# Order of the DMA issues and of the statistics in a 128-image group norm, depthwise and mixing convolution kernel

## The edit

SP issues stack 0 (first half) ahead of image 3's first two quarters, which were ahead of it, and image 4 ahead of stack 1, which was in between its halves. The last two quarters of image 5 are issued at step 5, behind stack 2, instead of at step 0, and image 6 at steps 6 to 9 instead of 4 to 7 (at a given step SP first issues stacks, then stores, then loads); image 7 one step later. VectorE measures two pieces of image 3 at step 0, and does the mix table's scales while it would wait for image 0's group mean and deviation; ScalarE scales the mix table behind image 0's high parts. The warm-up has 31 matmuls instead of 28, of which 24 are ahead of image 1's means, 3 between means and variances, 4 behind. Means now come at the end of a conv and variances in the middle of the next (for image 3: means in the middle of conv 5, variances behind it). The scale and bias of image 2 are made at step 1 behind y_lo(1).

```diff
--- before.py
+++ after.py
@@ -78,12 +78,12 @@
 
 NORMALISED = [10, 10, 10, 12, 13, 15, 15, 17, 19, 20, 22, 24, 25, 25]
 NORM_AHEAD = 11
-MEASURED = [15, 15, 15, 18, 20, 22, 24, 25, 26, 27, 28, 29]
+MEASURED = [15, 17, 17, 19, 20, 22, 24, 25, 26, 27, 28, 29]
 STATS_AHEAD = 18
 LOAD_AHEAD = 22
 FIRST = 3
 LOADED = 5
-EARLY_LOADS = {5: [0, 0, 0, 0], 6: [4, 4, 6, 7], 7: [9, 10, 11, 12]}
+EARLY_LOADS = {5: [0, 0, 5, 5], 6: [6, 7, 8, 9], 7: [10, 11, 12, 13]}
 
 
 
@@ -93,8 +93,8 @@
 SCALAR_XN = (3, 4, 7, 8, 9)
 EARLY_Y = 2
 TAPS_AFTER = 1
-LATE_MEANS = (3, 4, 5)
-WARM_UP = 28
+SLIPPED = (3,)
+WARM_UP = (24, 3, 4)
 PIECES = [(0, 0), (1, 1), (2, 2), (3, 4)]
 QUARTERS = [(0, 0), (1, 1), (2, 2), (3, NCH - 1)]
 HALVES = [(0, 2), (3, NCH - 1)]
@@ -314,20 +314,19 @@
             for m in (1, 2):
                 for q in range(len(QUARTERS)):
                     load(m, q)
-            for q in range(2):
+            for copy in range(COPIES):
+                stack_first(0, copy, 0)
+            for q in (0, 1):
                 load(3, q)
             for copy in range(COPIES):
-                stack_first(0, copy, 0)
-            load(3, 2)
-            for copy in range(COPIES):
                 stack_first(0, copy, 1)
-            load(3, 3)
-            for copy in range(COPIES):
-                stack_first(1, copy, 0)
+            for q in (2, 3):
+                load(3, q)
             for q in range(len(QUARTERS)):
                 load(4, q)
-            for copy in range(COPIES):
-                stack_first(1, copy, 1)
+            for h in range(2):
+                for copy in range(COPIES):
+                    stack_first(1, copy, h)
             for t in range(T + STORE_LAG):
                 for m in range(2, B):
                     if t == normalised_step(m) + 1:
@@ -472,16 +471,16 @@
             nc.scalar.activation(stacked[:, 1, :, :].bitcast(F32).rearrange("p k n -> p (k n)"), nothing,
                                  ACT.Identity).then_inc(stack_zeroed[1], 1)
             act.wait_ge(stack_zeroed[1], 1)
-            act.wait_ge(y_scale_made, 1)
-            nc.scalar.activation(mix_rows, mix_rows, ACT.Identity, scale=mix_inv[:, 0:1]).then_inc(mix_scaled, 1)
-            act.wait_ge(mix_scaled, 1)
-            nc.scalar.activation(mix_w16[:, 0, :], mix_rows, ACT.Identity).then_inc(mix_scaled, 1)
             deviation(0)
             place_free(0)
             for t in range(NCH):
                 high_part(t)
                 if t in SCALAR_XN:
                     normalised_chunk(t).then_inc(second_xn_made, 1)
+            act.wait_ge(y_scale_made, 1)
+            nc.scalar.activation(mix_rows, mix_rows, ACT.Identity, scale=mix_inv[:, 0:1]).then_inc(mix_scaled, 1)
+            act.wait_ge(mix_scaled, 1)
+            nc.scalar.activation(mix_w16[:, 0, :], mix_rows, ACT.Identity).then_inc(mix_scaled, 1)
             deviation(1)
             place_free(1)
             for t in range(NCH, NCH + 3):
@@ -645,9 +644,11 @@
                 nc.vector.scalar_tensor_tensor(tap_part[:], tap_lo32[:], lo, tap_part[:],
                                                ALU.mult, ALU.add).then_inc(taps_made, 1)
 
-            def mix_scales():
+            def mix_largest():
                 link(nc.vector.tensor_reduce(mix_max[:, :], mix_rows, AX.X, ALU.max, apply_absolute_value=True))
                 link(nc.vector.tensor_scalar(mix_max[:, :], mix_max[:, :], 1e-30, None, ALU.max))
+
+            def mix_scales():
                 link(nc.vector.reciprocal(mix_inv[:, :], mix_max[:, :]))
                 nc.vector.scalar_tensor_tensor(y_scale[:, :], tap_max[:, TILES:TILES + 1], Y_SCALE, mix_max[:, :],
                                                ALU.mult, ALU.mult).then_inc(y_scale_made, 1)
@@ -665,10 +666,11 @@
                 if c == TAPS_AFTER:
                     tap_scales()
                     part_taps()
-                    mix_scales()
             channel_stats(0)
+            mix_largest()
             channel_gap(0)
             channel_spread(0)
+            mix_scales()
             scale_and_bias(0)
             dve.wait_ge(norm_ready, 1)
             for t in range(2):
@@ -687,7 +689,6 @@
             channel_gap(2)
             channel_spread(2)
             y_lo(0)
-            scale_and_bias(2)
 
             for t in range(T):
                 chain(t, 0)
@@ -699,6 +700,8 @@
                 chain(t, 2)
                 if t > 0:
                     y_lo(t)
+                if t == 1:
+                    scale_and_bias(2)
                 chain(t, 3)
             for t in range(mixed_by(T - 2), T):
                 add_residual(t)
@@ -716,7 +719,7 @@
                 wait(pe, y_lo_made, t + 1 - YR)
                 for k in range(PASSES):
                     if k == PASSES // 2:
-                        statistics(t)
+                        middle_statistics(t)
                     for j in range(TILES):
                         if j == TILES - 1:
                             off = (k // 3 - 1) * PITCH + k % 3 - 1
@@ -760,36 +763,39 @@
                                           spread[:, :], start=True, stop=True)
                 mm.then_inc(group_var_made, 1)
 
-            def warm_up():
+            def warm_up(n):
 
                 pe.wait_ge(stack_zeroed[ER - 1], ZEROED[ER - 1])
-                for k in range(WARM_UP):
+                for k in range(n):
                     nc.tensor.matmul(out_ps[0:96, 0, 0:TILES * 120], stacked[:, ER - 1, 0, 0:96],
                                      stacked[:, ER - 1, :, 0:120], start=True, stop=True)
 
-            def late_means(t):
-                for m in LATE_MEANS:
-                    if t == CHAIN_STEP[m] + 1:
+            def middle_statistics(t):
+                for m in range(2, B):
+                    if m in SLIPPED and t == CHAIN_STEP[m] + 2:
                         means(m)
-
-            def statistics(t):
-
+                    if m not in SLIPPED and t == (2 if m == 2 else CHAIN_STEP[m] + 2):
+                        variances(m)
+
+            def late_statistics(t):
                 for m in range(2, B):
-                    if m not in LATE_MEANS and t == (1 if m == 2 else CHAIN_STEP[m] + 1):
+                    if m not in SLIPPED and t == (1 if m == 2 else CHAIN_STEP[m] + 1):
                         means(m)
-                    if t == (2 if m == 2 else CHAIN_STEP[m] + 2):
+                    if m in SLIPPED and t == CHAIN_STEP[m] + 2:
                         variances(m)
 
             pe.wait_ge(tables_loaded, 16)
             means(0)
             variances(0)
-            warm_up()
+            warm_up(WARM_UP[0])
             means(1)
+            warm_up(WARM_UP[1])
             variances(1)
+            warm_up(WARM_UP[2])
             pe.wait_ge(weights_made, TILES)
             for t in range(T):
                 conv(t)
-                late_means(t)
+                late_statistics(t)
                 if t == MIX_LAG:
                     pe.wait_ge(mix_made, 1)
                 for i in range(mixed_by(t - 1), mixed_by(t)):
```

## The computation

```python
# x: (128, 128, 48, 48) f32; group norm over 32 groups of 4 channels, no affine part
x = x + conv(_gn(x))
# conv: depthwise on five blocks of channels, then 1x1 mixes
yc = _dwconv(xc, cen_tensor)                        # 32 channels, 3x3
yh = _dwconv(xh, dir_tensor[:, None, :])            # 24 channels, 5 taps along a row
yv = _dwconv(xv, dir_tensor[:, :, None])            # 24, down a column
yd1 = _dwconv(xd1, dir_tensor[:, :, None] * eye)    # 24, diagonal
yd2 = _dwconv(xd2, dir_tensor[:, :, None] * eye[:, ::-1])
out_cen = mix(cen2cen, yc) + mix(par2cen, yh + yv) + mix(dia2cen, yd1 + yd2)
od_cen = mix(cen2dir, yc)
out_dirs = [od_cen + mix(dir2dir, t) for t in (yh, yv, yd1, yd2)]
```

## Where the time went without the edit

| what | value |
|---|---|
| time, median of 3 runs | 229.81 us (228.79 to 231.53) |
| the profiled execution's own time | 230.32 us |
| its span on the slowest core (core 1) | 228.5 us |
| spans of all cores | 224.6 to 228.5 us |
| PE, DVE, ACT, POOL busy | 90%, 78%, 71%, 61% |
| first conv matmul | 22.06 us |
| DVE's four operations on the mix table (mix_scales) | 8.48 to 9.40 us |
| the norm's scale and bias of image 0 made | 13.98 us |
| mean DMA rate over the span | 298 GB/s |
| a quarter of an image, load | 240.0 KB (three of four), 432.0 KB (the last) |

### One profiled run, no edit

How to read it: one execution, slowest core, us unless ns; L and a number is a source line. 1 busy time by engine, 2 the same in 40 slices (tenths; PEclk the granted TensorE clock), 3 DMA queues, 4 the chain that set the end, 5 groups by cost and what they waited for, 6 DMA issues and landing times.

```text
span 228.5 us, 9684 instructions; the slowest of 8 cores (224.6 to 228.5 us)
## 1 busy us (share of the span) xinstructions
PE 205.6 (90%) x4124; PEld 164.7 (72%) x4124; DVE 177.6 (78%) x406; ACT 161.5 (71%) x254; POOL 139.7 (61%) x178
## 2 busy tenths in 40 slices
PE   0098889939999999999999999999999999999992
PEld 0054565626999878898689877796996899877880
DVE  3877799974789899979888969799898974645544
ACT  7353995996667888888978977878877888622230
POOL 9934789687824767768575849495757668530000
PEclk9999999997999999999999999999999999999999
DMA  6999789999997499999999999999999929496225
GB/s 154 262 300 335 262 202 348 366 391 368 330 327 263 161 332 270 402 284 400 339 378 310 396 314 367 332 334 367 323 389 348 367 100 361 159 340 251 89 96 191
DMA packets 30570, 68.02 MB, mean 298 GB/s; under 512 B 6976, under 2 KB 20416, under 8 KB 30528
## 3 DMA queue, kind: packets, MB, share of 16 engines
q1 hardware_dynamic: 23664, 54.34, 70.1%
q0 software_dynamic: 6720, 12.91, 16.0%
q10 hardware_dynamic: 144, 0.17, 0.2%
HBM read 19.05 MB, written 18.87 MB: 166 GB/s over the span
## 4 chain that ended last, share of the span: by engine, by line
PE 54%; DMA 22%; DVE 11%; SPq 7%; issue 2%; ACT 2%; POOL 1%; DVEq 0%; ACTq 0%
PE y_ps L727 37%; DMA images<-x 17%; PE out_ps L740 12%; DMA stacked<-split 5%; PE out_ps L767 4%; DVE piece_stats L526 3%; DVE images L620 2%; SPq L286 2%; DVE y_sb L613 2%; SPq L294 2%; SPq L308 1%; SPq L269 1%; ACT split L440 1%; DVE newton L558 1%; POOL split L381 1%
## 5 line engine op out<-in xcount | busy, mean ns | idle before, releaser
L727 PE MATMUL y_ps<-stacked,conv_w 128*32 128x480 f16 (+1 forms) x2880 | 176.6, 363 | 3.8 <-DMA stacked<-split 3.4
L727 PEld LDWEIGHTS y_ps<-stacked,conv_w 128*32 128x32 f16 x2880 | 124.8, 97 | 27.7 <-DMA stacked<-split 3.9
L381 POOL TENSOR_TENSOR split<-xn_piece,split 128x480 f16<-128x480 f32 (+1 forms) x75 | 76.8, 1035 | 51.7 <-ACT split L440 49.9
L456 ACT ACTIVATE y_sb<-y_ps,y_scale 128x480 f16<-128x480 f32 (+1 forms) x80 | 51.4, 643 | 44.6 <-PE y_ps L727 44.3
L740 PE MATMUL out_ps<-y_sb,mix_w 128*32 128x480 f16 (+1 forms) x960 | 80.4, 361 | 0.1
L613 DVE SCALAR_TENSOR_TENSOR y_sb<-y_ps,y_scale,y_sb 128x480 f16<-128x480 f32 (+1 forms) x80 | 54.8, 685 | 25.9 <-ACT y_sb L456 25.7
L440 ACT ACTIVATE split<-images,norm_bias,norm_scale 128x480 f16<-128x480 f32 (+1 forms) x80 | 60.2, 761 | 2.3 <-DVE norm_bias L568 2.3
L526 DVE BATCH_NORM_STATS2 piece_stats<-images 128x6 f32<-128x480 f32 (+1 forms) x80 | 49.3, 631 | 10.3 <-DMA images<-x 10.2
L434 ACT ACTIVATE xn_piece<-images,norm_bias,norm_scale 128x480 f32<-128x480 f32 (+1 forms) x71 | 54.0, 762 | 4.1 <-DVE norm_bias L568 3.9
L740 PEld LDWEIGHTS out_ps<-y_sb,mix_w 128*32 128x32 f16 x960 | 48.1, 97 | 7.9 <-DVE images L620 0.6
L620 DVE SCALAR_TENSOR_TENSOR images<-out_ps,images 128x480 f32<-128x480 f32 (+1 forms) x80 | 50.0, 628 | 0.0
(11 more groups left out here) (40 smaller groups left out, 48.1 us busy)
## 6 DMA issues: line engine op xcount, KB each, us to landing
stacked<-split SPq DMA_DIRECT2D x42, 299.8 KB, 5.0
stacked<-split POOLq DMA_DIRECT2D x84, 149.9 KB, 5.5
out<-images SPq DMA_DIRECT2D x49, 240.0 KB, 6.3
images<-x SPq DMA_DIRECT2D x48, 240.0 KB, 7.1
images<-x SPq DMA_DIRECT2D x16, 432.0 KB, 6.5
out<-images SPq DMA_DIRECT2D x15, 432.0 KB, 7.7
stacked<-split SPq DMA_DIRECT2D x6, 375.0 KB, 3.3
stacked<-split SPq DMA_DIRECT2D x6, 224.5 KB, 4.8
```

Source lines behind the costliest of these rows:

```text
L381: nc.gpsimd.tensor_tensor(rows(split[:, m % NR, 1, :], at, ROWS[c]), xn(t).rearrange("p (r w) -> p r w", w=HW), rows(split[:, m % NR, 0, : ...
L456: nc.scalar.activation(y_sb[:, t % YS, 0, 0:n], y_ps[:, t % YR, 0:n], ACT.Identity, scale=y_scale[:, 0:1]).then_inc(y_hi_made, 1)
L727: mm = nc.tensor.matmul(y_ps[WIDE * j:WIDE * (j + 1), t % YR, 0:ROWS[c] * HW], conv_w16[:, j, k, :], rows(stacked[:, m % ER, j, :], BASE + ...
```

## Forecast, written ahead of the run

It took TensorE to bound the kernel from piece 10 on: 3.4 (wait) + 1.7 (clock) + 2.0 (start) = 7.1 us, less about 1.7 us for a remaining wait or time given back, leaves 5.4 us: 224.4 us, range 221.8 to 228.2.

## Timing with the edit

Change in run time: +1.0%.

| | before | changed |
|---|---|---|
| median, the same 16 rounds | 230.1 us | 232.22 us |
| ratio changed / before, 95% interval | | 1.0101 (1.0071 to 1.013) |
| profiled execution, slowest core's span | 228.5 us | 230.0 us (core 6) |
| spans of all cores | 224.6 to 228.5 us | 227.6 to 230.0 us |

The forecast was 224.4 us with a range up to 228.2; the change made the kernel 1.0% slower.

What follows compares the result with a forecast made beforehand.

Steps and rivals of the forecast that it cites:

- a hole that image 4 would fill: At 24 to 27 us, DMA engines half idle; image 4, now ahead of stack 1, fills that, about 1.5 us more.
- Moving four quarter loads behind stack 2: Ahead of piece 10: 1,152 KB moved behind stack 2, at 379 GB/s worth 3.0 us of its landing.
- in about 7 us: Stack 2's landing time ahead of piece 10, 11.85 us before, was to fall to about 7 us.
- The wait for stack 2: TensorE's wait ahead of piece 10, idle through 48 to 51 us; removing it was to gain 3.4 us.
- The term for the start: From kernel start to piece 10: mix scales, warm-up and image 3's statistics changes bring TensorE there about 2 us earlier.
- the wait of 1.1 us for image 3's statistics: Ahead of piece 10: this 1.06 us wait was to go, as part of the 2.0 us earlier start.
- The 0.9 us of mix scales: At the kernel's start: the mix table's scales, 0.9 us, were to leave the path to image 0's norm.
- 1.7 us of low clock: Behind the wait at piece 10: clock 0.66 for 3 us, 0.89 for 6 us; gain 1.0 + 0.7 = 1.7 us.
- The forecast's way to a slower end: At 48 to 60 us: moved loads delay stack 3 or statistics, 5 us wait, 232 us; slower by over 1%: 0.06.

## Looking back

### Why the prediction was wrong

**The main cause.** The change issues image 4's four quarter loads (1,152 KB) ahead of stack 1, the DMA copies from which TensorE convolves image 1. Stack 1's first half then lands at 36.6 us instead of 31.0 (medians over the cores), 8.2 us behind its last issue instead of 3.3, and TensorE waits 3.7 us ahead of piece 5, the first piece of image 1. With these three copies put back ahead of image 4, and everything else of the change kept, piece 5 started at 32.8 us and the kernel took 228.3 us, 0.989 (0.9857 to 0.9922) of the time before; with the change as it was, 1.0101 (1.0071 to 1.013).

**The step that failed.** The prediction read a DMA share of 0.50 at 24 to 27 us as a hole that image 4 would fill for 1.5 us of profit, and never asked what would be queued behind image 4. Stack 1 is issued from 26.8 us on, when the loads in front of it have been issued for only 0 to 3 us. They fill the hole in share (0.57 to 0.92 in the median) and then carry on through 36 us, at 241 to 399 GB/s on core 6. A half-idle stretch just ahead of an urgent transfer isn't free. The three copies of the first half took a median of 7.2 us to land behind image 4, and 4.4 us ahead of it. The Trainium skill, DMA: Bandwidth & Descriptors, section Queues, rings and completion order, says that on each DMA engine the descriptors of SP's row are consumed in ring order; the 7.2 and 4.4 us agree with that.

**Stack 2 came earlier, and it earned nothing.** Moving four quarter loads behind stack 2 was to be worth 1,152 KB / 379 GB/s = 3.0 us. Stack 2 landed at 47.2 us instead of 50.2, but that the difference is 3.0 is luck: with the loads of images 5 and 6 put back ahead of it, the rest changed, it landed at 49.2, so the move is worth 2.0. It was also to land in about 7 us. SP's last copy took 5.0 us instead of 9.6, but GpSimd issues copies of stack 2 too, and those landed last on every core, in both kernels. The wait for stack 2, 2.6 us in the median, vanished. But TensorE comes to piece 10 only at 50.5 us, as late as before, since the same time has been spent at piece 5. The kernel with the loads put back took 1.0082 (1.0054 to 1.011) of the time before, no more than the changed one.

**The term for the start was too large.** TensorE was to reach piece 10 2 us earlier. With SP's order left as before and only the statistics, warm-up and scales changed, piece 5 did start 2.0 us earlier (32.8 against 34.8). But TensorE was free for piece 10 at 47.2 us against 47.5, 0.3 us earlier: the wait of 1.1 us for image 3's statistics came back as 0.7 us ahead of piece 6 and 0.8 us ahead of piece 8. The 0.9 us of mix scales taken out of VectorE's way gave nothing either. On some cores VectorE waited for image 0's load instead (0.9 us on core 0), and image 0's scale and bias were ready at 13.9 us, against 14.0 before. That kernel took 0.9943 (0.9918 to 0.9967). The loss comes from SP's part: alone it gave 1.0056 (1.0017 to 1.0095).

**What the prediction left out: a second limit behind the first.** It took TensorE as bound by nothing else once stack 2 was there. Up to piece 10 the two kernels are level (50.3 and 50.5 us); by piece 15 the changed one is 3.5 us behind, at the end 3.0. ScalarE has image 3's and 4's pieces (an f32 and an f16 part each, a new one every 0.68 us) between its y_hi, the f16 high parts of the convs' results, and in its program y_hi(6) stands ahead of image 3's first piece. Conv 6 ends at 43.1 us instead of 39.8, the wait and the low clock behind it both in it, so image 3's first high part starts at 44.5 us instead of 41.4. From there ScalarE is busy but for 0.4 us on core 6: y_hi(11) starts 3.4 us behind conv 11, image 5's spread (the value that its variances are made from) is late on VectorE, and TensorE waits 2.2 us for it in the middle of conv 13. Before, TensorE's own wait at piece 10 had let ScalarE catch up (0.6 us behind).

The run in which ScalarE left out the ten f32 parts of images 3 and 4 shows it: the wait at piece 5 stayed (3.4 us), that in piece 13 went to zero, pieces 13 to 15 took 4.8 us instead of 8.7, and the ratio was 0.993 (0.9899 to 0.996), 1.7% under the changed kernel. One distance tells the wait beforehand: from the start of ScalarE's first high part of image 3 to the start of piece 10. Over the single cores of all runs with ScalarE's full work, 8.4 us or more left at most 0.2 us of wait in piece 13, 7.1 to 8.1 us left 0.5 to 1.4, and 6.5 us or less left 1.9 to 2.2. It was 8.8 us before the change (median), 6.0 us with it, and 7.4 us with stack 1 put back, where 1.2 us of wait remained. So this limit also stands between the 228.3 us of that kernel and the 224.4 forecast; no run has both repairs. A sign of it stood in the trace before: on core 6, where stack 2 came earlier (piece 10 at 48.5 us), the distance was 7.2 us and TensorE already waited 1.4 us in piece 13.

**The clock.** The prediction took 1.7 us of low clock off and put none back. In the changed kernel both waits have a stretch at half clock behind them (0.51 at 39 to 42 us, 0.53 at 63 to 66 us on core 6). The 1.7 us were read from core 1; before the change only four cores of eight ran slow behind piece 10 (pieces 10 to 13 took 9.0 us there and 7.3 on the others). The Trainium skill, TensorE: Matmul & The Clock Gate, Part 1 on the clock gate, has two clock states, 1.2 and 2.4 GHz; the 0.51 and 0.53 agree with the lower of them, half of full speed.

**The forecast's way to a slower end** was 232 us, by a wait at a later place with the clock behind it, from the moved loads or VectorE's statistics waiting for them. The kernel took 232.2 us, but that is luck: with the loads back in their old place the wait in piece 13 was still 2.2 us, and the first new wait is at an earlier place, piece 5.

**A guess of ours that half fell.** We held that image 3's means, put into conv 5 behind the late stack, made ScalarE late and so the wait in piece 13. With the means back at the end of conv 4 that wait was still 2.2 us: on the slowest core the bias of image 3 was ready at 42.95 us, and ScalarE sat idle until conv 6 ended at 44.9. But the kernel took 1.0034 (1.0005 to 1.0064) instead of 1.0101, so the means' place does cost 0.7% behind a late stack 1, by piece 10 (49.2 us instead of 50.5).

**What stays open.** SP's part alone costs 0.6% and the rest alone gains 0.6%, yet together they cost 1.0%. That the gain of the rest is lost is shown: it lies ahead of piece 5, and with stack 1 late that piece starts at 36.6 us with the rest changed and at 36.9 without. What the changed kernel costs above SP's part alone looks like low clock. An estimate from the granted clocks and spans of all fast runs, (1 - clock) x span averaged over the cores, gives 2.6 us at low clock in the changed kernel, 2.1 with SP's part alone and 1.9 with the means moved back; the rest of the span is 226.1, 226.1 and 225.6 us. Why more cores drop their clock when image 3's means stand in conv 5 isn't settled.

### What to carry to other kernels

Before a transfer is moved ahead of another, look at what is issued behind it in the same program and how soon that is needed: low DMA share in a stretch says nothing about the time in which the moved bytes are still under way. When a wait is removed, ask which engine had been catching up in it; here ScalarE needed the old wait, and its lag behind the convs (0.6 us, then 3.4) could be read piece by piece. When a wait is taken out of one place, look for where it comes back: here 1.1 us returned as 0.7 and 0.8. Split a reordering into its parts in the first runs: here one of them, three copies long, was worth 2%.

### What the runs showed of the hardware

The same wait has a different price from core to core. In the changed kernel every core waits 2.2 us in piece 13. The windows of core 0, then of core 5, in the same execution:

```profile
63.00:66.00 3.00, 3.00 (x72) 2.37 (x68) 2.96 (x10) 1.55 (x4) 1.35 (x3) 1.00 1.01 367
```

```profile
63.00:66.00 3.00, 3.00 (x36) 1.58 (x32) 2.93 (x11) 0.66 (x1) 2.41 (x5) 0.50 1.03 368
```

Core 0 (and core 4) stays at a granted clock of 1.00 and runs pieces 13 to 15 in 7.0 us; core 5 falls to 0.50 and the same stretch takes 8.7 us. Two cores of eight keep the clock, six lose it, so against the 4.7 us of these two pieces before, 2.2 us of wait cost 2.3 or 4.0 us.
